# Expert tiles of a mixture-of-experts stage: plain fp32 first layer on two 64-row halves instead of split operands on 128 rows, with each pair's weights in one block of memory

## The diff under test

The splits go, on both sides. A token tile is multiplied by the identity in six plain matmuls, so that the same 64 channels stand on rows 0 to 63 and on rows 64 to 127. The first layer of one expert runs on the upper 64 rows of the array, that of the other on the lower 64, one plain fp32 matmul per block. The normalisation stage writes the weights of each expert as two pieces; GpSimd queues copies from memory to memory, during the first steps of the involution, that put together one block of 128 x 517 numbers (265 KB) for each of the 28 pairs. The expert stage reads two table numbers and loads one such block per tile.

```diff
+FIRST = HID + 1
+SECOND = HID // P * C + HID // P
+PACK = FIRST + 2 * SECOND
+PACK_B2, PACK_W2, PACK_B1 = HID, FIRST, FIRST + HID // P * C
...
-    packs = nc.dram_tensor("packs", (E, P, PACK), F32)
+    firsts = nc.dram_tensor("firsts", (E, C, FIRST), F32)
+    seconds = nc.dram_tensor("seconds", (E, P, SECOND), F32)
+    packs = nc.dram_tensor("packs", (DUOS, P, PACK), F32)
...
# normalisation stage, GpSimd: the splits of w1 and the five writes of packs become
+            for e in range(E):
+                pool.dma_start(firsts[E - 1 - e], first_s[:, e, :]).then_inc(packed, 16)
+                pool.dma_start(seconds[E - 1 - e], second_s[:, e, :]).then_inc(packed, 16)
...
# involution stage, GpSimd, ahead of its scatters
+            for u in range(1, E):
+                pool.wait_ge(z_done, NU * 2 * u)
+                duos = slice(u * (u - 1) // 2, u * (u + 1) // 2)
+                for half, part in ((0, firsts[u:u + 1].broadcast_to([u, C, FIRST])), (1, firsts[0:u])):
+                    pool.dma_start(packs[duos, C * half:C * (half + 1), 0:FIRST].rearrange("d c n -> c d n"),
+                                   part.rearrange("d c n -> c d n")).then_inc(paired, 16)
+                for side, part in ((0, seconds[u:u + 1].broadcast_to([u, P, SECOND])), (1, seconds[0:u])):
+                    at = FIRST + SECOND * side
+                    pool.dma_start(packs[duos, :, at:at + SECOND].rearrange("d p n -> p d n"),
+                                   part.rearrange("d p n -> p d n")).then_inc(paired, 16)
...
# expert stage, SyncE
-                lower = sp.value_load(spec[0:1, t, 1:2], min_val=0, max_val=E - 1)
-                upper = sp.value_load(spec[0:1, t, 2:3], min_val=0, max_val=E - 1)
+                duo = sp.value_load(spec[0:1, t, 1:2], min_val=0, max_val=DUOS - 1)
...
-                for i, expert in enumerate((lower, upper)):
-                    sp.dma_start(pack[t % WT][:, i, :], packs[bass.ds(expert, 1), :, :]
-                                 .rearrange("u p n -> (u p) n")).then_inc(pack_in[t % WT], 16)
+                sp.dma_start(pack[t % WT][:, :], packs[bass.ds(duo, 1), :, :]
+                             .rearrange("u p n -> (u p) n")).then_inc(pack_in[t % WT], 16)
...
# ScalarE: take_high (L1513) and VectorE: take_low (L1605) are gone
# TensorE
-                pe.wait_ge(low, t + 1)
+                pe.wait_ge(xt_in[t % XT], (t // XT + 1) * 16)
...
                 for j in range(TILE_BLOCKS):
-                    mm = nc.tensor.transpose(x_ps[:, P * j:P * (j + 1)],
-                                             pair[t % PT][:, j, :, :].rearrange("p a c -> p (a c)").bitcast(F32),
-                                             ident[:, :])
+                    for e in range(2):
+                        mm = nc.tensor.matmul(x_ps[C * e:C * (e + 1), P * j:P * (j + 1)],
+                                              xt[t % XT][:, j, 0:C], ident[:, :], start=True, stop=True)
...
-                e, blk = hb // BLK, hb % BLK
-                for at, last in ((0, False), (PACK_LO, True)):
-                    cols = slice(at + P * blk, at + P * (blk + 1))
-                    mm = nc.tensor.matmul(h_ps[n % HT][:, 0:N], pack[t % WT][:, e, cols].bitcast(F32R),
-                                          tok[t % 3][:, :], start=not last, stop=last)
-                mm.then_inc(h_done, 1)
+                blk, e = hb // 2, hb % 2
+                half = slice(C * e, C * (e + 1))
+                nc.tensor.matmul(h_ps[n % HT][:, 0:N], pack[t % WT][half, P * blk:P * (blk + 1)],
+                                 tok[t % 3][half, :], start=True, stop=True).then_inc(h_done, 1)
```

More of the change, by code:

```diff
@@ L26 @@
 HID = 256
-HB = E * HID // P
 EPS_C, EPS_BN, EPS_T = 1e-6, 1e-5, 1e-5
@@ L146, in __init__ @@
         self.token_id = sb("token_id", [P, CHUNKS, GROUP], I32)
-        self.steps = sb("steps", [P, E - 2])
         self.tile_no = sb("tile_no", [P, 2])
@@ L159, in metaformer_block @@
     co = nc.dram_tensor("co", (2, PARITY, G, 2, D, CH, 32 * W), F32)
-    packs = nc.dram_tensor("packs", (E, P, PACK), F32)
+    firsts = nc.dram_tensor("firsts", (E, C, FIRST), F32)
+    seconds = nc.dram_tensor("seconds", (E, P, SECOND), F32)
+    packs = nc.dram_tensor("packs", (DUOS, P, PACK), F32)
     token_rows = nc.dram_tensor("token_rows", (SPARE + TILE, ROW), F32)
-    tile_table = nc.dram_tensor("tile_table", (TABLE, 4), I32)
+    tile_table = nc.dram_tensor("tile_table", (TABLE, 2), I32)
     mixed = nc.dram_tensor("mixed", (TOKENS, C), F32)
@@ L170, in metaformer_block @@
         norm_stage(nc, x, conv_w1, conv_b1, gamma, beta, conv_w2, conv_b2, xs, rs, ones, vf,
-                   ident, affine, pick, wg, bg, w1, b1, w2, b2, tables, packs, token_rows)
-        conv_gate_stage(nc, x, xs, rs, ones, vf, co, affine, pick, tables, token_rows, tile_table)
+                   ident, affine, pick, wg, bg, w1, b1, w2, b2, tables, firsts, seconds, token_rows)
+        conv_gate_stage(nc, x, xs, rs, ones, vf, co, affine, pick, tables, token_rows, tile_table,
+                        firsts, seconds, packs)
         base = kept.enter_context(nc.sbuf_tensor("base", [P, CHUNKS // 2, CHUNK], F32))
@@ L178, in norm_stage @@
 def norm_stage(nc, x, conv_w1, conv_b1, gamma, beta, conv_w2, conv_b2, xs, rs, ones_rows, vf,
-               ident, affine, pick, wg, bg, w1, b1, w2, b2, tables, packs, token_rows):
+               ident, affine, pick, wg, bg, w1, b1, w2, b2, tables, firsts, seconds, token_rows):
     STEPS = P8 * UNITS
@@ L208, in norm_stage @@
         zeros = sb("zeros", [P, V_SIZE // P])
[L209 to L214, removed]
+        first_s = sb("first_s", [C, E, FIRST])
+        second_s = sb("second_s", [P, E, SECOND])
         whole = sb("whole", [P, DUOS], I32)
@@ L274, in norm_stage @@
         CLEARED = 14
-        EXPERTS = 7 * 16
+        EXPERTS = 9 * 16
         tab = tables
@@ L382, in _ @@
                 pool.dma_start(tab.wg_raw[rows, :], wg).then_inc(experts_in, 16)
[L383 to L387, removed]
+            blocks = HID // P
+            for blk in range(blocks):
+                pool.dma_start(second_s[:, :, C * blk:C * (blk + 1)],
+                               w2[:, P * blk:P * (blk + 1), :].rearrange("e p d -> p e d")).then_inc(experts_in, 16)
+                pool.dma_start(second_s[:, :, blocks * C + blk:blocks * C + blk + 1],
+                               b1[:, P * blk:P * (blk + 1)].rearrange("e (p u) -> p e u", u=1),
                                allow_slow_non_contiguous=True).then_inc(experts_in, 16)
+            pool.dma_start(first_s[:, :, 0:HID], w1.rearrange("e c n -> c e n")).then_inc(experts_in, 16)
+            pool.dma_start(first_s[:, :, HID:FIRST], b2.rearrange("e (d u) -> d e u", u=1),
+                           allow_slow_non_contiguous=True).then_inc(experts_in, 16)
             pool.dma_start(tab.bg_s[:, :], bg.partition_broadcast(P)).then_inc(experts_in, 16)
@@ L404, in _ @@
                       (tab.duo_step[:, 0:HALF_DUOS], -float(TILE)), (tab.duo_step[:, HALF_DUOS:], float(TILE))]
-            consts += [(tab.steps[:, i:i + 1], float((i + 2) * (i + 3) // 2 - (i + 2))) for i in range(E - 2)]
             for n, (part, value) in enumerate(consts):
@@ L442, in _ @@
             pool.tensor_copy(tab.tile_no[:, :], whole[:, E:E + 2]).then_inc(counted, 1)
[L444 to L455, removed]
-            pool.wait_ge(experts_in, EXPERTS)
[L458 to L465, removed]
+            pool.wait_ge(experts_in, EXPERTS)
+            for e in range(E):
+                pool.dma_start(firsts[E - 1 - e], first_s[:, e, :]).then_inc(packed, 16)
+                pool.dma_start(seconds[E - 1 - e], second_s[:, e, :]).then_inc(packed, 16)
             pool.wait_ge(counted, 11)
@@ L468, in _ @@
                          tab.blank[:, :, :]).then_inc(packed, 16)
-            pool.wait_ge(packed, 6 * 16)
+            pool.wait_ge(packed, (2 * E + 1) * 16)
         @block.scalar
@@ L710, in conv_run, with conv_gate_stage @@
     return co[s, img % PARITY, :, img // PARITY % 2, :, img // (2 * PARITY), pos:pos + size]
-def conv_gate_stage(nc, x, xs, rs, ones_rows, vf, co, affine, pick, tables, token_rows, tile_table):
+def conv_gate_stage(nc, x, xs, rs, ones_rows, vf, co, affine, pick, tables, token_rows, tile_table,
+                    firsts, seconds, packs):
     XN = D * P8 * WP
@@ L788, in conv_gate_stage @@
         duo_of = sb("gate_duo_of", [P, 2])
-        over = sb("gate_over", [P, 2, E - 2])
-        more = sb("gate_more", [P, 2])
         half = sb("gate_half", [P, 2])
-        table = sb("gate_table", [P, 2, 4])
-        table_i = sb("gate_table_i", [P, 2, 4], I32)
+        table = sb("gate_table", [P, 2, 2])
+        table_i = sb("gate_table_i", [P, 2, 2], I32)
         r_in = [sem(f"r_in{i}") for i in range(5)]
@@ L827, in conv_gate_stage @@
         table_done = sem("gate_table_done")
+        paired = sem("gate_paired")
         table_out = sem("gate_table_out")
```

(65 more changed lines are left out.)

5 lines of the change are left out of this document (removed).

## The program it belongs to

```python
x = x + _L0_conv_ref(_ln_c(x), ...)              # involution, K = 7, 16 groups
t = _to_tokens(x)                                # (16, 3136, 64)
t = t + _L0_ffn_ref(_ln_t(t), Wg, bg, W1, b1, W2, b2)

def _L0_ffn_ref(x, Wg, bg, W1, b1, W2, b2):      # E = 8, W1 (8, 64, 256), W2 (8, 256, 64)
    xf = x.reshape(-1, D)
    top_w, top_i = jax.lax.top_k(xf @ Wg + bg, 2)
    top_w = jax.nn.softmax(top_w, axis=-1)
    w_dense = jnp.sum(one_hot(top_i, E) * top_w[..., None], axis=1)
    for e in range(E):
        h = gelu(xf @ W1[e] + b1[e])
        out = out + w_dense[:, e:e + 1] * (h @ W2[e] + b2[e])
```

## The kernel as it stood

| what the page shows | value |
|---|---|
| span of the profiled execution | 2520.1 us |
| TensorE matmul busy, share of the span | 1980.0 us, 79% |
| VectorE, ScalarE, GpSimd | 60%, 33%, 38% |
| involution's plain fp32 matmul, 112 rows by 119 columns, 448 columns moving (L1083) | x1024, 436.7 us busy in all |
| its plain fp32 sums on quarters of the columns, 119 rows by 32, 448 moving (L1096) | x2048, 235.9 us busy in all |
| loads of packs (L1468) | x316, 321.5 KB each |
| loads of token rows (L1457) | x158, 120.0 KB each |
| scatter of results on GpSimd (L1498) | x474, mean 1019 ns |

### Profiler output for the unedited kernel

The page is one execution under the profiler, slowest core; times in us unless marked ns, Lnnn a source line. Parts: engine busy times, 40 slices in busy tenths (PEclk is TensorE's granted clock), DMA queues, the critical chain, the costliest instruction groups (busy, mean ns, idle before and its releaser), DMA issues. The chain is left out here.

```text
span 2520.1 us, 33300 instructions
## 1 busy us (share of the span) xinstructions
PE 1980.0 (79%) x10208; PEld 1208.5 (48%) x10208; DVE 1504.0 (60%) x2687; ACT 832.2 (33%) x1540; POOL 958.8 (38%) x1011
## 2 busy tenths in 40 slices
PE   8967889979898999999997330587887877878755
PEld 5734444445454555545554330355554554555534
DVE  4435566658788688887988443354454444544434
ACT  3421112122232232313232221355554545545520
POOL 6110000002433233441344656255565565555540
PEclk8978999989999999999998555789899889888975
DMA  9877777788787787878783221677776777676539
GB/s 283 180 150 184 191 186 190 190 197 210 204 212 197 202 215 204 222 200 205 219 211 98 66 60 60 176 209 204 203 205 197 199 199 206 196 199 197 163 113 352
DMA packets 286757, 475.90 MB, mean 189 GB/s; under 512 B 118192, under 2 KB 190435, under 8 KB 263613
## 3 DMA queue, kind: packets, MB, share of 16 engines
q1 hardware_dynamic: 183453, 410.36, 60.4%
q0 software_dynamic: 30528, 34.27, 5.0%
q10 hardware_dynamic: 72608, 29.25, 4.8%
HBM read 392.67 MB, written 83.77 MB: 189 GB/s over the span
## 5 line engine op out<-in xcount | busy, mean ns | idle before, releaser
L960 POOL DMA_INDIRECT token_rows<-gate_rows,gate_index x392 | 414.3, 1057 | 965.3 <-DVE gate_index L1288 852.5
L1498 POOL DMA_INDIRECT mixed<-exp_mix,exp_xt x474 | 483.2, 1019 | 390.1 <-DVE exp_mix L1631 255.1
L1166 DVE TENSOR_TENSOR prod<-z_ps,r_all 119x896 f32<-119x896 f32 x512 | 543.1, 1084 | 138.7 <-PE z_ps L1079 97.4
L1083 PE MATMUL z_ps<-xq,band 112*119 112x448 f32 x1024 | 436.7, 560 | 58.3 <-DVE prod L1166 45.9
L1521 ACT ACTIVATE exp_hid<-exp_h_ps,exp_pack 128x384 f32<-128x384 f32 x632 | 347.5, 574 | 386.0 <-remote 192.0
L1564 PE MATMUL exp_h_ps<-exp_tok,exp_pack 128*128 128x384 f32 x1264 | 295.2, 380 | 37.0 <-issue 32.7
L1083 PEld LDWEIGHTS z_ps<-xq,band 112*119 112x119 f32 x1024 | 180.3, 186 | 266.9 <-issue 192.4
L1564 PEld LDWEIGHTS exp_h_ps<-exp_tok,exp_pack 128*128 128x128 f32 x1264 | 240.5, 211 | 50.4 <-issue 39.0
L1573 PE MATMUL exp_y_ps<-exp_hid,exp_pack 128*64 128x384 f32 x1264 | 254.7, 527 | 0.0
L1096 PE MATMUL o_ps<-prod,pick 119*32 119x448 f32 x2048 | 235.9, 553 | 5.7 <-issue 3.9
L992 ACT ACTIVATE ob<-o_ps 128x448 f32<-128x448 f32 x64 | 34.8, 544 | 604.8 <-PE o_ps L1096 527.4
(11 more groups left out here) (205 smaller groups left out, 2183.0 us busy)
## 6 DMA issues: line engine op xcount, KB each, us to landing
xq<-xs SPq DMA_DIRECT2D x192, 896.0 KB
exp_pack<-packs SPq DMA_DIRECT2D x316, 321.5 KB
exp_xt<-token_rows SPq DMA_DIRECT2D x158, 120.0 KB
xs<-xpad SPq DMA_DIRECT2D x32, 448.0 KB, 5.8
co<-ob ACTq DMA_DIRECT2D x64, 224.0 KB
xin<-in_x_dram SPq DMA_DIRECT2D x8, 1568.0 KB, 11.9
merge_yt<-mixed ACTq DMA_DIRECT2D x28, 448.0 KB, 6.0
mixed<-exp_mix,exp_xt POOLq DMA_INDIRECT x474
```

The source lines that it names most:

```text
L960: pool.indirect_dma_start(out=token_rows[:, :], out_offset=bass.IndirectOffsetOnAxis(ap=index[b % RR][:, j:j + 1], axis=0), in_=rows[b % R ...
L1083: mm = nc.tensor.matmul(zt, band[t % BR][rows_in, at:at + MF], maps, start=True, stop=True)
L1166: nc.vector.tensor_tensor(prod[(NU * t + u) % PR][:, :, :].rearrange("p m (d x) -> p m d x", d=D), z_ps[(NU * t + u) % 3][0:MF, :, 0:CN].r ...
L1498: pool.indirect_dma_start(out=mixed[:, :], out_offset=bass.IndirectOffsetOnAxis(ap=xt[t % XT][:, j, ROW_ID:ROW_ID + 1].bitcast(U32), axis= ...
```

## Measured

Run time went down by 1.6%.

The changed kernel takes 2278.33 us (median of 5, 2274.47 to 2289.27), the kernel before 2317.02 us (median of 5, 2312.29 to 2321.83). The ratio is 0.9844, with a 95% interval of 0.982 to 0.9869: the change makes the kernel 1.3 to 1.8% faster, about 39 us where 70 were forecast.

What follows compares the result with a forecast made beforehand. Late weight supply was taken to leave TensorE idle in the 158 expert tiles. A gain of 110 us in the profiled execution, counted as 85, less 15 for copies, left 70: 2250 us, with 2175 to 2340 holding it 8 times in 10.

Steps and rivals of the forecast that it cites:

- A tile takes about 5.3 us, 1.1 of them idle.: Expert stage, recorded profile: about 5.3 us a tile, TensorE's own work 4.2 us, 1.1 us idle for want of supply.
- the sum: Expert tiles: from 5.3 to 4.5 us, taken as 0.7 us times 158, 110 us in the profiled execution.
- 8% shorter throughout: Whole kernel: the timed execution is 8% shorter than the profiled one, probably with fewer stalls, so 85 us count, not 110.
- TensorE's work stays near 4.2 us.: Expert tile: first layer from 1.64 to about 1.5 us, six doubling matmuls 0.75 against 0.49, if the row halves overlap.
- Idle goes because SyncE runs ahead.: Expert-tile supply: one of three issues, one of three reads, 378 of 763 KB go; most of the 1.1 us idle goes.
- ScalarE and VectorE lose their splits, which helps only latency.: Expert tiles: the splits removed from ScalarE and VectorE help only latency; no gain in time was counted.
- The halves of the rows overlap.: Expert first layer: row halves overlap as column halves do, so it goes from 1.64 to about 1.5 us.
- The rival: Expert first layer: row halves don't overlap, 2.9 us, 5.7 us of TensorE a tile, kernel about 2400 us; chance of slower 0.18.
- 7.4 MB of copies cost 15 us.: Early involution, DMA engines busy: 7.4 MB of small-packet copies cost perhaps 15 us, set against the gain.
- GpSimd allows 3.9 us.: Expert tile: GpSimd's three scatters, 1.3 us apart, allow 3.9 us a tile, below the forecast 4.5.

Runs made afterwards that it cites:

- second profile of the kernel before: The kernel before, with no edit, profiled once more because its recorded profile lasted 2520.1 us: time 2326.59 us, span 2324.8 us.

## Looking back

### Why the prediction was right in direction and too large in size

The forecast was 2250 us (2175 to 2340); 2278.33 us were measured, against 2317.02 for the kernel before: a gain of 39 us where 70 were forecast. That the range held the result says little, since it would have held 2317 as well.

The main cause of the gain is the lighter supply of the expert tiles, that is, what SyncE, the engine that issues the loads, reads and loads for each of them; against it stands more work on TensorE. In an ordinary profile of the kernel before (span 2324.8 us), ScalarE waited 70.4 us for late token rows and TensorE 27.7 us for late weights; the expert stage, from its first to its last first-layer matmul, took 674.8 us, and 637.3 us after the change, which is the whole gain of the kernel. Given back a third table read, a third issue and the old bytes, the changed kernel took 2330.84 us, 0.4% more than the kernel before. Added to the changed kernel, the old reads and issues alone cost 22.6 us of the stage, the old bytes alone 30.5 us, both 42.9 us. And with one weight load and two table reads instead of two and three, the kernel before, its amount of arithmetic kept, took 2278.6 us, as little as the changed kernel.

**"A tile takes about 5.3 us, 1.1 of them idle."** Wrong as the basis of the sum. That profile came from an execution 200 us longer than the timed ones, and I took the excess for something spread evenly ("8% shorter throughout"). It wasn't: 150.5 us of the 195.3 us by which it exceeded a second profile of the kernel before lay in the expert stage, 36.5 us between the end of the involution and the first expert tile, 8 us everywhere else. In an ordinary execution a tile takes 4.30 us on average, 0.65 us above its pace between stops, and not all of that is idle time: of 85 us so lost in a stretch of 560 us TensorE stood still for 62.5, and much of the rest went by in tiles right after a stop, such as one of 5.26 us without idle time at a granted clock of 0.68. The sum had slips too: from 5.3 to 4.5 us is 0.8 and not 0.7 us a tile, and the supply loses 384.5 of 763 KB, not 378, as the 265 KB of the new block are 258.5 KB in the units of the other figures.

**"TensorE's work stays near 4.2 us."** This is the step that failed most: the work did not stay, it grew. I added the durations of the groups, which overlap: 1.64 + 0.49 + 1.51 + 0.55 = 4.19 us, while from start to start a tile between stops took 3.65 us. After the change the same reading gives 4.07 us (1.49 + 0.71 + 1.39 + 0.48). The four parts are the first layer, the doubling (before: the transposes), the second layer and the transposes back. Of the 0.42 us by which the pace grew, 0.29 is the doubling of the tokens, six matmuls of plain fp32 in 0.71 us where three transposes took 0.42; the second layer gave back 0.06, the first layer stayed (1.48 and 1.49), and 0.18 came in between the transposes back and the next first layer, 0.48 us from start to start where it was 0.30. The Trainium skill, "TensorEngine Tiling (Array Packing)", section "Key Properties", says that a change of tiling mode drains TensorE. The trace fits that rule, since the full array now gives way to row halves at this place, and the 0.48 us stood in every run of the changed kernel; no run here tries the rule by itself. So the change removed the 0.65 us a tile that the stops cost and added 0.42 us of TensorE's work; the difference times 157 is 36 us. With three transposes in place of the six doubling matmuls, the changed kernel took 2265.86 us.

**"Idle goes because SyncE runs ahead."** Right as to what happened: SyncE's waits for free buffers rose from 31.2 us in all to 163.5 us, and TensorE was busy in every one of 560 us. As a cause it is half of it. With the old bytes but the new reads and issues SyncE ran ahead as well (169.4 us of waits in 560 us), and the stage was still 30.5 us longer. Reads and bytes both had to fall; I had named both and not weighed them.

**"ScalarE and VectorE lose their splits, which helps only latency."** Open. In the kernel before, a late load of token rows held ScalarE at its split, with gelus behind it; no run takes out the split alone. It may be a part of why the old supply cost the changed kernel 43 us of its stage above TensorE's own pace, and the kernel before 102 us.

**"The halves of the rows overlap."** Right: eight instructions go by in 1.49 us, 0.19 us each, where the pace over nearly the full height is 0.37 us; 1.5 us were forecast. But the eight of the old first layer had taken 1.48 us from start to start as well, so the 0.14 us that this was to save was not there. The rival, 2.9 us and 2400 us in all, needed the halves to run one after another.

**"7.4 MB of copies cost 15 us."** Too much. From the first to the last of its plain fp32 matmuls on 112 rows the involution took 1158.8 us in the second profile of the kernel before and 1165.2 us in the changed kernel, 6 us more, about the spread from one profile to another.

**"GpSimd allows 3.9 us."** Right: three scatters, one right behind the other, take 3.87 us. In the changed kernel it was no limit, and even with three transposes in place of the six matmuls TensorE's own parts add up to 3.89 us.

### What to carry to other kernels

Before a trace is used for sizes, compare its span with the timed executions; where they differ by more than the effect in question, its stops are not those of the executions that are timed. Read the pace of an engine from start to start in a stretch without stops, not from the sum of durations, and do it for the kernel before too: a change that lightens the supply can gain no more than the distance from the average to that pace, less what it adds to the pace. A loader that never waits for a free buffer is a sign of a supply limit, and both its instructions per tile and the bytes must then be counted. One that does wait doesn't rule it out: with the old bytes SyncE waited 169.4 us for free buffers, and the stage was still 30.5 us longer.

### What the runs showed of the hardware

- The time that SyncE needs for a load and the table read that goes with it is far above the shown issue time: 1.1 us (2.24 us for two reads and two loads), of which 0.34 us is shown; a third read and load make it 3.28 us. Of the third, about 0.55 us is the read (the gap ahead of the weight load grows from 0.80 to 1.35 us). The address itself costs little: with the third load at a fixed address it was 3.24 us.
- An in-order engine that fetches ahead for later tiles passes its wait on to the current ones. One late row load of 3.04 us on ScalarE held up gelus behind it, and TensorE's row named ScalarE, not the load.
- A stop of TensorE can cost more than it lasts. After one of 2.26 us the next tile took 5.26 us without idle time instead of 3.65, at a mean granted clock of 0.68. In a stretch of 560 us the clock was 0.97 in the kernel before, with its stops, and 1.00 after the change, without them.
- An execution of the same program can be longer by 195 us mainly through stops of TensorE in one stage (150.5 us in the expert tiles). In that trace ScalarE waited 178.2 us, 52 times, between 1450 and 2390 us for what the profile calls "remote"; the second trace of the kernel before has no such wait in the expert stage. What it was stays open.
